# Top-k routing and dispatch worked into two attention stages instead of run as stages after them

### Which function is being tuned?

```python
t = _to_tokens(x)
t = t + _L2_attn_ref(_ln_t(t), Wq, bq, Wk, bk, Wv, bv)          # softmax attention within an image
t = t + _L2_ffn_ref(_ln_t(t), router_w, w1, w2, w3)
t = t + _L3_attn_ref(_ln_t(t), W)
t = t + _L3_ffn_ref(_ln_t(t), gate_w, gate_b, w1, b1, w2, b2)

def _L2_ffn_ref(x, router_w, w1, w2, w3):
    logits = flat @ router_w.T
    topk_probs, topk_idx = jax.lax.top_k(softmax(logits), 2)
    topk_probs = topk_probs / (sum(topk_probs) + 1e-09)
    ...  # out = sum over the 2 experts of gate * (w2 @ (silu(w1 @ x) * (w3 @ x)))

def _L3_ffn_ref(h, gate_w, gate_b, w1, b1, w2, b2):
    probs = softmax(x @ gate_w + gate_b)
    idx = argmax(probs); prb = probs[idx]
    pos = cumsum of one_hot(idx) over all tokens, at the token's own expert, - 1
    kept = pos < C                                                # C = 1.25 * T / E
    ...  # y = (w2 @ relu(w1 @ x + b1) + b2) * prb * kept
```

### Which lines change?

Each attention stage takes the routing of the mixture that follows. While image n is attended to, image n-1 gets its layernorm statistics, n-2 is normalized, turned, scored and has its choice begun, n-3 gets the rest of the choice, gates and ranks, and n-4 is scattered; three drain rounds after the last image finish the rest. The loop over images is written out. The probability sums of l2a move from GpSimd to VectorE, the squares of the layernorm from VectorE to ScalarE. The router's matmuls are 4 per image on pairs of blocks. The gated experts' weights are loaded during l2a and turned on TensorE and copied by ScalarE in the drain rounds. `dispatch_phase` is gone; its operations per step on VectorE are as they were, on 64 elements per partition (one image) instead of 128 (two).

```diff
-def attention_phase(nc, tag, state, ident, scale, load_weights, own_kv, pending, spent):
...
             prologue()
-            step(0, 0, 0)
-            with eng.Fori(0, TURNS) as j:
-                for i in range(1, AHEAD + 1):
-                    step(AHEAD * j + i, i % AHEAD, j + i // AHEAD)
-            for n in range(1 + TURNS * AHEAD, NIMG):
+            for n in range(NIMG):
                 step(n, n % AHEAD, n // AHEAD)
...
+                plain.finish(sp)
+            if weights:
+                sp.wait_ge(weights.s_zero, 1)
+                for e in range(NEXP):
+                    weights.load(sp, e, e % 2)
...
+            def scatter(m, mod):
+                if there(m):
+                    wait_apart(pool, s_r_idx, m + 1, s_carrier)
+                    if capacity is not None:
+                        wait_apart(pool, s_put_x, m + 1, s_carrier)
+                    for b in range(NBLK):
+                        for k in range(picks):
+                            pool.indirect_dma_start(
+                                table_r, bass.IndirectOffsetOnAxis(ap=r_idx[mod][:, b, k:k + 1], axis=0),
+                                put_x[mod][:, b, :], None, bounds_check=table_r.shape[0] - 1, oob_is_err=False).then_inc(s_put[mod], 16)
...
             def step(n, mod, round):
-                gather(n + 4, ahead(mod, 4))
-                for v in range(UNITS):
-                    if not pending:
-                        add_probs(pool, n, v)
-                    if v == 6:
-                        rstds(n + 3)
+                gather(n + 4, ahead(mod, 4), 0)
+                scatter(n - 4, back(mod, round, 4)[0])
+                r_rstds(n - 1)
+                gather(n + 4, ahead(mod, 4), 1)
+                rstds(n + 3)
             steps(pool, prologue, step)
+            scatter(NIMG - 4, (NIMG - 4) % AHEAD)
+            r_rstds(NIMG - 1)
+            for m in range(NIMG - 3, NIMG):
+                scatter(m, m % AHEAD)
+            for i in range(AHEAD):
...
                     else:
-                        dve.wait_ge(s_ln, n * LN_STEPS + 3)
-                        dve.tensor_tensor(sq[:], xc[:], xc[:], ALU.mult).then_inc(s_ln, 1)
+                        dve.wait_ge(s_sq, n + 1)
+                        dve.tensor_reduce(sqsum[:], sq[:], AX.X, ALU.add).then_inc(s_ln, 1)
...
+            def r_normalize(r, mod, round):
...
+                if there(r):
+                    dve.wait_ge(s_r_rstd, r + 1)
+                    if capacity is None:
+                        wait_above(dve, s_put[mod], round * PER)
+                    else:
+                        wait_above(dve, s_put_x, r - 2)
+                    wait_above(dve, s_r_T_ps, r - 2)
+                    dve.tensor_tensor(r_xn[mod][:], r_xc[:], r_rstd[:].unsqueeze(2).to_broadcast([P, NBLK, C]),
+                                      ALU.mult).then_inc(s_r_xn, 1)
...
             def step(n, mod, round):
                 one, two, three = ahead(mod, 1), ahead(mod, 2), mod
                 for v in range(UNITS):
-                    if pending:
-                        if v:
-                            add_probs(dve, n, v - 1)
-                        elif not isinstance(n, int) or n > 0:
-                            add_probs(dve, n - 1, UNITS - 1)
+                    if v:
+                        add_probs(dve, n, v - 1)
+                    elif not isinstance(n, int) or n > 0:
+                        add_probs(dve, n - 1, UNITS - 1)
                     if v == 2:
                         add_context(n - 1, 1)
...
                     row_max(n + 1, one, v)
                     if v == 0:
                         normalize(n + 2, two)
+                        if picks > 1:
+                            choose(n - 3, 1)
+                    if v == 1:
+                        r_normalize(n - 2, *back(mod, round, 2))
+                        combine(n + 3, round + 1, three)
+                    if v == 2:
+                        weigh(n - 3)
                     if v == 3:
-                        combine(n + 3, round + 1, three)
+                        r_statistics(n - 1, 0)
                     if v == 4:
                         place(n + 6, three)
+                        ranks(n - 3, *back(mod, round, 3))
                     if v == 5:
                         statistics(n + 3, 0)
                     if v == 6:
+                        r_statistics(n - 1, 1)
                         statistics(n + 3, 1)
+                    if v == 7:
+                        choose(n - 2, 0)
...
-            if pending:
-                add_probs(dve, NIMG - 1, UNITS - 1)
+            add_probs(dve, NIMG - 1, UNITS - 1)
             add_context(NIMG - 1, 1)
+            for n in range(NIMG, NIMG + 3):
+                if picks > 1:
+                    choose(n - 3, 1)
+                r_normalize(n - 2, (n - 2) % AHEAD, (n - 2) // AHEAD)
+                r_statistics(n - 1, 0)
+                weigh(n - 3)
+                ranks(n - 3, (n - 3) % AHEAD, (n - 3) // AHEAD)
+                r_statistics(n - 1, 1)
+                choose(n - 2, 0)
+            if tiles:
+                tile_tables()
...
+            def square(n):
+                if there(n):
+                    act.wait_ge(s_ln, n * LN_STEPS + 3)
+                    act.activation(sq[:], xc[:], ACT.Square).then_inc(s_sq, 1)
...
+                    act.copy(put_x[mod][:, :, 0:C], r_xn[mod][:]).then_inc(s_put_x, 1)
...
+                    act.copy(r_T[:], ps_p[:]).then_inc(s_r_T, 1)
...
+                    act.copy(logits[:], ps_p[:, 0:WIDE].rearrange("p (b e) -> p b e", e=NEXP)).then_inc(s_l, 1)
...
+                    act.activation(expo[:], work[:], ACT.Exp).then_inc(s_expo, 1)
...
+                    act.copy(counts[:], ps_p[:, 0:WIDE + NEXP]).then_inc(s_c, 1)
...
                         copy_row(n, mod, 1)
+                    if v == 1:
+                        exp_logits(n - 3)
                     if v == 2:
                         copy_xT(n + 2, two)
+                        copy_put(n - 2, *back(mod, round, 2))
                     if v == 3:
+                        copy_counts(n - 3)
                         copy_k(n + 2, two)
                     if v == 4:
                         copy_ctx(n, 0)
+                        copy_turned(n - 2)
                         copy_q(n + 2, two, 0)
+                        r_square(n - 1)
                     if v == 5:
+                        copy_logits(n - 2)
                         copy_row(n + 1, one, 0)
+                    if v == 6:
+                        square(n + 3)
                     if v == 7:
                         copy_q(n + 2, two, 1)
...
+            for n in range(NIMG, NIMG + 3):
+                exp_logits(n - 3)
+                copy_counts(n - 3)
+                copy_put(n - 2, (n - 2) % AHEAD, (n - 2) // AHEAD)
+                copy_turned(n - 2)
+                r_square(n - 1)
+                copy_logits(n - 2)
+                if weights:
+                    for e in EXPERTS[n - NIMG]:
+                        weights.keep(act, e, *w_ps[e % 2])
...
+            def r_turn(m, mod):
+                for b in range(NBLK // 2):
+                    last = pe.transpose(ps_p[:, b * P:(b + 1) * P], r_xn[mod][:, 2 * b:2 * b + 2, :].rearrange("p b c -> p (b c)"),
+                                        ident[:])
+                last.then_inc(s_r_T_ps, 1)
+            def r_scores(m):
+                if has_bias:
+                    pe.matmul(ps_p[:, 0:WIDE], ones[0:1, :], r_bias[:].rearrange("p b e -> p (b e)"), start=True, stop=False,
+                              skip_group_check=True)
+                for b in range(NBLK // 2):
+                    last = pe.matmul(ps_p[:, 2 * b * NEXP:2 * (b + 1) * NEXP], r_T[:, b * P:(b + 1) * P],
+                                     rw[:].rearrange("p i e -> p (i e)"), start=(b == 0 and not has_bias), stop=True,
+                                     skip_group_check=True)
+                last.then_inc(s_l_ps, 1)
...
+                pe.wait_ge(s_hot, m + 1)
...
+                for b in range(NBLK - 1):
+                    after = NBLK - 1 - b
+                    pe.matmul(ps_p[:, (b + 1) * NEXP:WIDE], ones_b[:], chosen[:, b:b + 1, :].to_broadcast([P, after, NEXP]),
+                              start=False, stop=(b == NBLK - 2), skip_group_check=True)
...
                         turn_x(n + 2, two)
                     if v == 3:
+                        if ranked:
+                            pe.wait_ge(s_c, n - 2)
                         project_k(n + 2, two)
-                    if v == 4:
+                    if v == 4 and more:
+                        if begun:
+                            pe.wait_ge(s_r_T, n - 1)
                         project_q(n + 2, two, 0)
...
                         finish(n, 0)
-                    if v == 7 and there(n + 2):
+                    if v == 7 and more:
```

(224 more changed lines are left out.)

480 lines of the change are left out of this document (134 added, 346 removed).

### Where does the old version spend its time?

One profiled execution on the slowest core, in us unless ns is written; L12 is line 12 of the kernel. 1 busy time (PEld: TensorE's weight loads), 2 busy tenths in 40 slices (PEclk: granted clock), 3 DMA queues, 4 the chain that ended last, 5 costly groups with the idle time before them and its releaser, 6 DMA issues. The chain is left out here.

```text
span 4029.1 us, 88701 instructions
## 1 busy us (share of the span) xinstructions
PE 3026.3 (75%) x30777; PEld 1451.7 (36%) x30923; DVE 2377.6 (59%) x3938; ACT 1610.8 (40%) x2419; POOL 1869.0 (46%) x2076
## 2 busy tenths in 40 slices
PE   5994888878885999964313999999946888943585
PEld 3452444444442334333211222222212333343353
DVE  3775878778785566655431444444426888763464
ACT  1322777767673554520001444444423444410232
POOL 0002666656663566647774111111146766057674
PEclk9996999999997999975556999999977999955797
DMA  1113000000000000001101111111111100010113
GB/s 38 45 44 129 13 14 13 9 14 13 14 9 6 1 0 0 1 11 40 39 34 29 35 36 37 36 35 35 36 27 19 19 18 17 1 26 18 31 40 103
DMA packets 216482, 109.26 MB, mean 27 GB/s; under 512 B 188875, under 2 KB 192240, under 8 KB 216153
## 3 DMA queue, kind: packets, MB, share of 16 engines
q1 hardware_dynamic: 187624, 70.81, 7.3%
q0 software_dynamic: 28528, 34.01, 3.0%
HBM read 56.75 MB, written 51.02 MB: 27 GB/s over the span
## 5 line engine op out<-in xcount | busy, mean ns | idle before, releaser
L2242 DVE TENSOR_TENSOR l2e_h<-l2e_act,l2e_ps 114x512 f32<-114x512 f32 x432 | 297.3, 688 | 513.3 <-ACT l2e_act L2216 513.3
L1034 PE MATMUL dcn_ps_t<-dcn_win,dcn_hat_x 64*32 64x160 f32 x18496 | 495.4, 326 | 68.5 <-issue 34.5
L2267 PE MATMUL l2e_ps<-l2e_xT,l2e_wi 64*114 64x512 f32 x1728 | 465.3, 630 | 0.7 <-ACT l2e_xT L2204 0.7
L2216 ACT ACTIVATE l2e_act<-l2e_ps 114x512 f32<-114x512 f32 x432 | 258.0, 597 | 374.9 <-PE l2e_ps L2267 374.9
L1034 PEld LDWEIGHTS dcn_ps_t<-dcn_win,dcn_hat_x 64*32 64x32 f32 x18496 | 297.4, 108 | 213.7 <-issue 208.5
L1278 POOL DMA_INDIRECT l3a_got<-l_y_table,l3a_idx x256 | 278.6, 1088 | 104.5 <-issue 76.2
L2193 POOL COPY l2e_wi<-l_w_in 128x684 f32 x72 | 54.5, 757 | 568.2 <-PE l2e_ps L2267 560.2
L1845 POOL DMA_INDIRECT l_x_table<-l2d_put_x,l2d_idx x256 | 260.5, 1018 | 81.6 <-issue 81.6
L942 DVE TENSOR_TENSOR dcn_prod<-dcn_ps_t,dcn_hat_y 128x640 f32<-128x640 f32 x289 | 237.1, 820 | 97.4 <-PE dcn_ps_t L1034 94.9
L840 POOL TENSOR_TENSOR dcn_two<-dcn_prod_p 128x256 f32<-128x256 f32 x288 | 185.2, 643 | 231.0 <-DVE dcn_prod_p L942 220.0
L942 DVE TENSOR_TENSOR dcn_prod_p<-dcn_ps_t,dcn_hat_y 128x640 f32<-128x640 f32 x289 | 237.8, 823 | 88.4 <-PE dcn_ps_t L1034 86.1
(11 more groups left out here) (435 smaller groups left out, 5896.7 us busy)
## 6 DMA issues: line engine op xcount, KB each, us to landing
l2e_x<-l_x_table SPq DMA_DIRECT2D x144, 128.0 KB, 2.3
l_y_table<-l2e_y SPq DMA_DIRECT2D x72, 128.0 KB, 1.9
l_x_table<-dcn_zeros POOLq DMA_DIRECT2D x12, 512.0 KB, 9.4
l3e_x<-l_x_table SPq DMA_DIRECT2D x40, 132.0 KB, 2.3
dcn_rows<-rows_by_column SPq DMA_DIRECT2D x17, 256.0 KB, 2.7
front_xin<-in_x_dram SPq DMA_DIRECT2D x8, 512.0 KB, 4.4
rows_by_column<-front_yT SPq DMA_DIRECT2D x32, 128.0 KB, 2.1
l_y_by_token<-dcn_zeros POOLq DMA_DIRECT2D x8, 512.0 KB, 19.0
```

Source lines behind the costliest of these rows:

```text
L1034: last = pe.matmul(ps_t[u % 2][t * W:(t + 1) * W, r, b * ROOM:b * ROOM + SPAN], hat_x[pk][own, at * W:(at + 1) * W], win[par][own, :, :, a ...
L2216: act.activation(act1[c % 2][0:chunk, :], ps_1[c % 2][0:chunk, :], ACT.Silu).then_inc(s_act, 1)
L2242: dve.tensor_tensor(h[at][0:chunk, :], act1[c % 2][0:chunk, :], ps_3[c % 2][0:chunk, :], ALU.mult).then_inc(s_h, 1)
L2267: last = pe.matmul(ps[c % 2][0:chunk, :], wi[par][half, c * chunk:(c + 1) * chunk], xT[par][half, :], start=True, stop=True)
```

### How long did it take before?

| | us |
|---|---|
| measured, median of 3 | 4029.78 |
| profiled execution, its own time / its span | 4030.88 / 4029.1 |
| first attention l2a ends, l2d runs | at 1765, from 1765 to 2165 (400) |
| second attention l3a, then l3d | from 2970 to 3528 (558), then to 3763 (235) |
| l2a, one image in the steady stretch | 27.4 (304 of 32 score matmuls per image in the 260 us after 1500) |
| l3a, one image in the steady stretch | 29.8 (86 of 8 row maxima per image in 3090 to 3410) |
| granted TensorE clock, whole span | 0.874 of full speed |

### Faster or slower?

The kernel now needs 6.9% less time.

The kernel after takes 3752.36 us (median, 3751.88 to 3753.47) against 4030.0 us before: ratio 0.931, interval 0.9299 to 0.9322, 278 us less. The forecast was 3835 us, in a range from 3740 to 3940.

What follows compares the result with a forecast made beforehand. GpSimd's scatter issue was taken to bound the dispatch stages, TensorE l2a, TensorE and VectorE l3a. Terms -400 - 235 + 194 + 123 + 75 + 50 = -193, with slightly warmer clock: 3835 us, range 3740 to 3940.

Steps and rivals of the forecast that it cites:

- Removed stages less their drains: Dispatch stages between attention and experts: 400 and 235 us go, drains of about 75 and 50 us come back.
- The first attention: l2a: VectorE's added work lengthens each of 16 images by 12 us, +194 us in all.
- VectorE's work in an image: l2a: old work, sums, second layernorm and routing steps make 37 us per image, 39.5 with waits.
- The old work: VectorE in l2a before the change: 36.15 of 60 us busy, at 27.4 us per image 16.5 us.
- The routing steps: VectorE in l2a: some 40 added steps on 64 elements, 0.24 us each with gap, 9.6 us per image.
- the second layernorm: VectorE in l2a: five added passes of 0.69 us less the square it sheds, about 2.1 us per image.
- The second attention: l3a: GpSimd's gathers, scatters and powers lengthen each of 16 images by 7.7 us, +123 us in all.
- GpSimd's own work: l3a: 16 gathers and 8 scatters, 33 us, plus two small powers set the image at about 37.5 us.
- The way to slower: Both attentions: routing steps and ps_p handovers block the fixed order, images reach 50 and 48 us, 4170 us; slower 0.05.

### Why was the prediction right in its direction and missed one of its terms?

The main cause of the 278 us: two stages in which one engine, GpSimd, issued scatters, 400 and 235 us, were laid under attention stages in which that engine had room. What stands between attention and experts fell from 421.8 to 103.3 us and from 241.5 to 63.7 us, 496 us together; the attention stages, slower by 83 and 123 us, gave 206 of them back, and a slower start of the second attention 11. With only the first mixture's routing moved the kernel took 3794.2 us, so that one is worth 235 us and the second, added to it, 42.

Removed stages less their drains, the rounds after the last image in which the routing is finished: forecast 325 and 185 us, measured 318.5 and 177.8. This step was right. The dispatch stages were bound by GpSimd's issue of scatters, about 1.34 us each, and what cannot be hidden is the last images' scatters.

The first attention: forecast +194 us, 12 us more for each of 16 images; measured +83. This is the term that was mis-sized. It came out 111 us too high; the removed stages gave 14 us less than forecast and the second attention started 11 us later, and what remains is about the 83 us by which the time lies below the forecast. The mechanism was right: VectorE became the limit, busy 38 of 40 us. The size was not: the first two images, whose routing had not begun, took 28.3 and 29.1 us, near the old 28.1, the next eleven 34.5 on average, and the last two 3.2 and 6.9 us more than before. That is 6.4 us more in a steady image and not 12.

VectorE's work in an image was put at 37 us, with 2.5 us of waits. It was busy 189.2 of 200 us, which is 32.5 us per image, and idle 1.9. Three things made the work smaller than the sum.

- The old work was read off a stage in which GpSimd summed the probabilities, and that slowed VectorE: in the kernel before with the sums moved to VectorE alone, the add to the state fell from 970 to 426 ns and the square from 1706 to 682 ns. With the scaled mean (413 to 171) that is 2.4 us per image which the moved sums pay back.
- The sum added whole durations, but in the profile an operation starts before the one ahead of it has ended: in these 200 us the durations add up to 203.3 us, 2.4 us per image more than the engine was busy. In the kernel before it was 0.5 us (90.0 against 87.4 in 140 us), so 1.9 us of the forecast were never there.
- The routing steps were put at 9.6 us with the gaps between them. Their rows give 46.3 us in the 200, 8.0 per image, and about 1 us of gaps, in which the engine is not busy: a good estimate, 1.6 us above the busy time.

Two terms went the other way. The old work was 17.5 us per image rather than 16.5 (busy 87.4 of 140 us, in steady images of 28.1 us and not the 27.4 of the forecast), and the second layernorm added about 2.5 us rather than 2.1. Together that makes 4.5 us.

Putting the sums on VectorE looks odd when VectorE is the limit. With the sums back on GpSimd between the scatters the kernel took 3848 us (one run), 96 more: GpSimd was then full (194 of 200 us with its gaps), and one of VectorE's steps on 64 elements took 1656 ns on average instead of 230. The Trainium skill, page "SBUF — State Buffer", section "Who interferes with whom", says that a VectorE instruction with two SBUF inputs contends with a GpSimd instruction that reads SBUF, that the ports they share are an exclusive lock, and that the order of issue decides who blocks. The trace agrees on the first: such a step, started at 1505.55 us, took 3.09 us and ended 0.1 us after a GpSimd sum of 1506.17 to 1508.55; the row maximum, which reads PSUM, kept 1.22 us beside the same sums, and beside scatters alone the steps with two inputs kept 0.23 us. The order of issue it does not bear out: by the profile's starts the step that was held up is the earlier of the two.

The second attention: forecast +123 us, measured +123.0, but not for the reason given. The forecast had GpSimd's own work, 37.5 us per image, set the pace. That work is about 35.6; the images with gathers took 40.4 to 41.0 us, with GpSimd itself waiting, and the last three 31.6 to 26.8. The cause is a ring through the order of two engines: VectorE's variance, late in its step, released GpSimd, behind whose wait stood eight gathers (11 us) and then the power that VectorE needed at the start of its next step, 4.5 us late in every image. Moving that power ahead of the gathers alone did nothing (3763 us): VectorE stood 4.9 us for the gathers' data instead. With all gathers ahead of the wait the kernel took 3690 us, 62 less than the changed kernel, at 35.6 us per image. So the equality of the two 123s is chance.

The way to slower, images of 50 and 48 us, did not come: the extra handovers of the shared PSUM bank cost TensorE 19 us of waiting for VectorE in 200 us of the first attention, where VectorE was the limit in any case. Writing out the loop, done alone, gave 0.999 of the time before (0.998 to 0.9999).

TensorE's waits behind the 19 us, 1500 to 1700 us:

```profile
PE l2a_ps_p L1877 <- DVE l2a_ctxt L1645: 11.7, 6, 2.0
PE l2a_ps_p L1862 <- DVE l2a_ctxt L1645: 7.6, 6, 1.4
```

### What carries over to other kernels?

A stage that is bound by one engine's issue can be laid under another stage in which that engine has room; count what it adds to the busiest engine there, and what stays as a drain. Read an engine's load from rows in which its neighbour will do what it does after the change: VectorE operations beside GpSimd's sums were up to 2.5 times as long before, and seven to ten times in one experiment. Compare busy time with busy time: durations that overlap in the profile add up to more than the engine's share, here by 2.4 us in an image of 34.4. In a fixed order, put nothing long between a wait for another engine and what that engine needs back next; if moving one item only moves the wait, the next item behind the same wait closes the same ring.

### What did the runs show of the hardware?

The mean time of two VectorE operations on 8 and 64 elements, each with two inputs in SBUF, went from 163 and 230 ns to about 1.6 us when GpSimd ran sums of 2.4 us at the same time; single ones took up to 3.1 us and ended with the sum. Beside indirect DMAs alone these operations kept their 163 and 230 ns. An operation with one input did not keep its time in every case: the scaled mean of the routing's layernorm, on 8 elements, took 170 ns in the first three images of the first attention, before the scatters began, and 356 to 370 ns beside them (1500 to 1700 us).

An indirect DMA of 128 rows, gather or scatter, cost GpSimd 0.95 us on average in a stretch with VectorE idle (48 in 60 us) and 1.13 us in the first attention with VectorE busy 38 of 40 us, each time with a gap of 0.30 us before the next.

TensorE's granted clock was 0.88 in a stretch of l3a in which it was busy 31 of 40 us, a mean between its two levels, 1.2 and 2.4 GHz. It was at the full level, 1.00, in a stretch with 39 of 40 us busy and in one of the first attention with 35 of 40.
